# A negated mean in GpSimd's normalised rows, and a new order of the five queues

## The diff under test

VectorE writes a negated mean `nmean` behind every group of statistics. GpSimd's rows then compute (x + nmean) * rstd where they computed (x - mean) * rstd, and its bases use hadd = rstd * nmean, added where rstd * mean was subtracted. The calls of all five queues (SyncE, GpSimd, ScalarE, VectorE, TensorE) come in a new order, and the passing matmul groups have new places and banks; the calls themselves are the same. The diff is cut to the arithmetic, GpSimd's first calls, TensorE's first calls and TensorE's last calls; the rest reorders calls in the same manner.

```diff
@@ tiles
+        nmean = tile(ctx, "nmean", [P, NT])
@@ the passing groups: (what, n, bank), first line of each
-        PASSING = [("context", 0, 7), ("project", 0, 5), ("project", 1, 4), ("xn", 0, 7), ("xn", 1, 5), ("energy", 0, 3),
+        PASSING = [("context", 0, 5), ("project", 0, 7), ("xn", 0, 3), ("energy", 0, 4), ("project", 1, 1), ("context", 1, 0),
...
@@ SyncE, first calls
+            projection(1)
             contexts(0)
-            projection(1)
             projection(0)
             rows(1)
-            gate_value(1)
             rows(2)
             contexts(1)
             rows(3)
+            gate_value(2)
             gate_value(0)
+            gate_value(1)
             gate_value(3)
-            gate_value(2)
...
@@ GpSimd, def rows
-                    g.tensor_scalar(dst[:, t, :], src[:, tt, :], mv[:, tt, 0:1], rstd[:, 0, tt:tt + 1],
-                                    ALU.subtract, ALU.mult).then_inc(done, 1)
+                    g.tensor_scalar(dst[:, t, :], src[:, tt, :], nmean[:, tt:tt + 1], rstd[:, 0, tt:tt + 1],
+                                    ALU.add, ALU.mult).then_inc(done, 1)
@@ GpSimd, def base
-                g.tensor_tensor(hadd[:, tiles(b)], rstd[:, 0, tiles(b)], mv[:, tiles(b), 0], ALU.mult).then_inc(base_step, 1)
+                g.tensor_tensor(hadd[:, tiles(b)], rstd[:, 0, tiles(b)], nmean[:, tiles(b)], ALU.mult).then_inc(base_step, 1)
...
-                    g.tensor_scalar(xb[:, t, :], xa[:, t, :], hfac[:, t:t + 1], hadd[:, t:t + 1], ALU.mult, ALU.subtract).then_inc(base_done, 1)
+                    g.tensor_scalar(xb[:, t, :], xa[:, t, :], hfac[:, t:t + 1], hadd[:, t:t + 1], ALU.mult, ALU.add).then_inc(base_done, 1)
@@ GpSimd, first calls
             rows1(0)
             rows1(1)
             rows1(2)
+            probs1(0)
             rows1(3)
-            probs1(0)
             ternary_sum(0)
+            ternary_sum(1)
             probs1(1)
-            ternary_sum(1)
             probs1(2)
@@ VectorE, def stats
                 dve.wait_ge(mv_done, bn_count[0])
+                v.tensor_scalar(nmean[:, sl], mv[:, sl, 0], -1.0, None, ALU.mult)
@@ TensorE, first calls
             turn_context(0)
             project1(0)
+            rows1(0)
+            energy(0)
             project1(1)
-            rows1(0)
+            turn_context(1)
+            project1(2)
             rows1(1)
-            energy(0)
-            project1(2)
             energy(1)
-            turn_context(1)
             energy(2)
             probs(0)
             weight_sum(0)
-            rows1(2)
             mix(0)
...
@@ TensorE, last calls
             down(4)
             down(5)
             gate4(6)
+            gate4(7)
             up4(6)
-            gate4(7)
+            gate4(8)
             up4(7)
-            gate4(8)
+            up4(8)
             gate4(9)
-            up4(8)
+            gate4(10)
             up4(9)
-            gate4(10)
+            up4(10)
             gate4(11)
-            up4(10)
+            up4(11)
             down(6)
             down(7)
-            up4(11)
             down(8)
```

More of the change, by code:

```diff
@@ new lines, in xattn_ffn_kernel @@
+        PASSING = [("context", 0, 5), ("project", 0, 7), ("xn", 0, 3), ("energy", 0, 4), ("project", 1, 1), ("context", 1, 0),
+                   ("project", 2, 2), ("xn", 1, 4), ("energy", 1, 5), ("energy", 2, 7), ("probs", 0, 1), ("mean", 0, 6),
+                   ("mix", 0, 1), ("project", 3, 2), ("kv", 0, 5), ("xn", 2, 7), ("kv", 1, 1), ("kv", 2, 4), ("probs", 1, 6),
+                   ("kv", 3, 0), ("mix", 1, 7), ("turn", 0, 2), ("probs", 2, 3), ("energy", 3, 5), ("vo", 0, 4), ("turn", 1, 7),
+                   ("mix", 2, 0), ("vo", 1, 7), ("hidden_in", 0, 6), ("xn", 3, 3), ("value", 0, 2), ("gate", 0, 5),
+                   ("gate", 1, 6), ("gate", 2, 0), ("value", 1, 1), ("probs", 3, 4), ("mean", 1, 5), ("vo", 2, 6),
+                   ("value", 2, 1), ("gate", 3, 2), ("value", 3, 4), ("qk", 0, 5), ("qk", 1, 2), ("turn", 2, 1), ("mix", 3, 7),
+                   ("turn", 3, 3), ("turn", 4, 0), ("gate", 4, 6), ("vo", 3, 4), ("gate", 5, 3), ("qk", 2, 1), ("hidden", 0, 0),
+                   ("hidden", 1, 5), ("turn", 5, 6), ("value", 4, 2), ("out", 0, 4), ("out", 1, 0), ("gate", 6, 3),
+                   ("qk", 3, 6), ("gate", 7, 0), ("qk", 4, 4), ("vo", 4, 3), ("turn", 6, 2), ("rows", 0, 5), ("vo", 5, 1),
+                   ("turn", 7, 2), ("value", 5, 3), ("qk", 5, 6), ("vo", 6, 7), ("qk", 6, 5), ("vo", 7, 3), ("value", 6, 4),
+                   ("qk", 7, 7), ("value", 7, 6), ("out", 2, 7), ("out", 3, 7), ("gate", 8, 7), ("rows", 1, 7), ("gate", 9, 7),
+                   ("value", 8, 7), ("gate", 10, 7), ("gate", 11, 7), ("value", 9, 7), ("value", 10, 7), ("value", 11, 7),
+                   ("out", 4, 7), ("out", 5, 7), ("rows", 2, 7), ("gate", 12, 7), ("rows4", 0, 7), ("gate", 13, 7),
+                   ("gate", 14, 7), ("gate", 15, 7), ("value", 12, 7), ("value", 13, 7), ("value", 14, 7), ("value", 15, 7),
[3 rows of a table added]
@@ L388, in _ @@
             raw(0)
+            raw(1)
+            norm_weight()
             raw(2)
-            raw(1)
+            raw(5)
+            raw(3)
             raw(6)
-            raw(3)
-            raw(5)
             raw(4)
+            mask_bytes()
+            raw(8)
             turn_rows(1)
-            raw(8)
             raw(9)
-            mask_bytes()
             raw(7)
+            turn_hidden(2)
             eighth(0)
-            eighth(1)
-            turn_hidden(2)
-            eighth(2)
+            turn_hidden(3)
             turn_rows(2)
-            turn_hidden(3)
-            eighth(3)
             turn_rows(3)
             turn_hidden(4)
+            eighth(1)
             turn_hidden(5)
+            eighth(2)
             turn_hidden(6)
+            scales()
+            eighth(3)
             turn_hidden(7)
-            scales()
             for n in range(NT // 2):
@@ L566, in _ @@
             rows3(0)
+            base(2)
             outputs_split(0)
-            base(2)
             outputs_split(1)
-            outputs_split(2)
             normalise(0, 0)
@@ L631, in _ @@
             eighths_out(6)
+            eighths(7)
             normalise(16, 0)
-            eighths(7)
             normalise(16, 1)
             eighths_out(7)
+            eighths(8)
             normalise(17, 0)
             normalise(17, 1)
-            eighths(8)
+            integers(6)
+            eighths_out(8)
             normalise(18, 0)
             normalise(18, 1)
-            integers(6)
-            eighths_out(8)
+            eighths(9)
+            eighths_out(9)
             normalise(19, 0)
+            integers(7)
@@ L848, in fuse_high @@
                 a.activation(f_hi[:, c % KI, :], fuse[:, c % KI, :], ACT.Copy).then_inc(f_hi_done, 1)
-            context_high(0)
+            projected1(0)
             values_high(0)
-            projected1(0)
+            rows1(0)
+            exps1(0)
+            projected1(1)
+            projected1(2)
             sums(0)
-            projected1(1)
-            rows1(0)
+            sums(1)
+            probs1(0)
+            values_high(1)
+            exps1(1)
             rows1(1)
[L857 to L862, removed]
             exps1(2)
             sums(2)
-            projected1(3)
+            rows1(2)
             turned_kv(0)
@@ L883, in _ @@
             silu_direct(0, 0)
+            silu_direct(0, 1)
+            context_high(0)
+            rows1(3)
+            silu_direct(1, 0)
+            probs1(3)
+            silu_direct(1, 1)
+            fused_queries(0)
             fused_outputs(1)
-            silu_direct(0, 1)
+            turned(2)
             fused_outputs(2)
-            silu_direct(1, 0)
-            turned(2)
-            silu_direct(1, 1)
+            fused_queries(1)
+            rounded(0)
             turned(3)
-            fused_queries(0)
-            rows1(3)
+            rounded(1)
             turned(4)
[L894 to L897, removed]
+            silu_direct(2, 0)
             fused_outputs(3)
-            rounded(1)
-            silu_direct(2, 0)
-            turned(5)
             hidden(0)
             hidden(1)
+            turned(5)
             silu_direct(2, 1)
+            fused_queries(2)
             fused_queries(3)
             silu_direct(3, 0)
+            context_high(1)
+            turned(6)
+            rows3(0)
+            silu_direct(3, 1)
+            fused_queries(4)
             fused_outputs(4)
-            rows3(0)
-            turned(6)
-            silu_direct(3, 1)
             fused_outputs(5)
@@ L1027, in _ @@
             probs(14, 1)
+            queries(17)
             gate_copy(7, 0)
             exps(16, 1)
-            queries(17)
+            gate_copy(7, 1)
+            silu(6)
+            outputs(14)
             probs(15, 0)
-            gate_copy(7, 1)
-            outputs(14)
-            silu(6)
```

(330 more changed lines are left out.)

552 lines of the change are left out of this document (253 added, 299 removed), and 3 rows, old and new, of the table PASSING.

## The program it belongs to

```python
def _layernorm(x, axis=-1, eps=1e-05):
    m = jnp.mean(x, axis=axis, keepdims=True)
    v = jnp.var(x, axis=axis, keepdims=True)
    return (x - m) / jnp.sqrt(v + eps)
...
    # x: (4, 256, 256) f32, ctx_1024: (4, 256, 128) f32, 16 heads of 128 on 8 key/value heads
    x = x + _L0_xattn_ref(_layernorm(x, axis=-1), ctx_1024, L0_xattn_Wq, L0_xattn_bq, L0_xattn_Wk, L0_xattn_bk)
    x = x + _L0_ffn_ref(_layernorm(x, axis=-1), L0_ffn_w_norm, L0_ffn_w_gv, L0_ffn_w_out)   # ternary weights, rounded rows
    x = x + _L1_xattn_ref(_layernorm(x, axis=-1), ctx_1024, mask_BxS2_bf1, L1_xattn_Wq, L1_xattn_Wk, L1_xattn_Wv, L1_xattn_Wo)
    x = x + _L1_ffn_ref(_layernorm(x, axis=-1), L1_ffn_gate_w, L1_ffn_up_w, L1_ffn_down_w,
                        L1_ffn_gate_scale, L1_ffn_up_scale, L1_ffn_down_scale)               # fp8-rounded weights
    return x
```

## Where the time went without the edit

| what | before |
|---|---|
| time, median of 3 runs | 341.55 us (341.51 to 342.88) |
| profiled execution: its own time, its span | 341.42 us, 339.6 us |
| PE busy | 316.8 us (93%) |
| DVE busy | 246.9 us (73%) |
| ACT busy | 236.0 us (69%) |
| POOL (GpSimd) busy | 230.4 us (68%) |
| chain that ended last, by engine | PE 57%, POOL 19%, ACT 9%, issue 7%, DVE 6%, DMA 1% |

### Its profile

The page is one execution under the profiler, slowest core; times in us unless marked ns, Lnnn a source line. Parts: engine busy times, 40 slices in busy tenths (PEclk is TensorE's granted clock), DMA queues, the critical chain, the costliest instruction groups (busy, mean ns, idle before and its releaser), DMA issues.

```text
span 339.6 us, 6606 instructions
## 1 busy us (share of the span) xinstructions
PE 316.8 (93%) x2208; PEld 280.6 (83%) x2208; DVE 246.9 (73%) x708; ACT 236.0 (69%) x543; POOL 230.4 (68%) x316
## 2 busy tenths in 40 slices
PE   3789798799999999999989999999999999999894
PEld 3577386688999898999988889999999989998783
DVE  3587799689897676998856688776746657875475
ACT  3589886676676697986767786846839998862250
POOL 4979654966588895795987856878677268773101
PEclk9799999999999999999999999999999999999998
DMA  7991052004034000011000001020000000000011
GB/s 193 391 377 61 0 147 72 0 2 142 0 101 118 0 18 2 0 32 33 3 1 0 2 2 32 2 48 2 0 2 0 3 1 3 0 2 0 2 62 62
DMA packets 17456, 16.28 MB, mean 48 GB/s; under 512 B 9104, under 2 KB 14864, under 8 KB 17424
## 3 DMA queue, kind: packets, MB, share of 16 engines
q1 hardware_dynamic: 16864, 15.61, 14.9%
q10 hardware_dynamic: 560, 0.26, 0.3%
HBM read 12.85 MB, written 1.05 MB: 41 GB/s over the span
## 4 chain that ended last, share of the span: by engine, by line
PE 57%; POOL 19%; ACT 9%; issue 7%; DVE 6%; DMA 1%; POOLq 0%; DVEq 0%; ACTq 0%
PE pb L1804 37%; POOL xn L442 6%; PE pb L2030 6%; PE pb L2082 5%; POOL sm L516 3%; POOL rstd L436 3%; PE pb L2125 2%; ACT sm L811 2%; PE pb L1879 2%; POOL xb L481 2%; POOL step L522 1%; DMA xa<-in_x 1%; ACT oT_hi L824 1%; PE pb L1971 1%; ACT pT_hi L818 1%
## 5 line engine op out<-in xcount | busy, mean ns | idle before, releaser
L516 POOL TENSOR_SCALAR sm<-sm,srec,mask_all 128x256 f32<-128x256 f32 x128 | 70.1, 561 | 44.7 <-DVE srec L1352 44.6
L811 ACT ACTIVATE sm<-sm,smin 128x256 f32<-128x256 f32 x128 | 63.8, 502 | 10.3 <-DVE smin L1346 9.5
L1346 DVE CUSTOM_DVE_ANT_0 sm<-pb,mask_all 128x256 f32<-128x256 f32 x128 | 48.3, 418 | 5.8 <-PE pb L1804 5.5
L1356 DVE TENSOR_TENSOR pT_lo<-pb,pT_hi 128x512 fp32r<-128x512 f32 x64 | 43.2, 684 | 6.6 <-ACT pT_hi L818 6.2
L818 ACT ACTIVATE pT_hi<-pb 128x512 fp32r<-128x512 f32 x64 | 37.0, 592 | 11.4 <-PE pb L2030 11.1
L1804 PE MATMUL pb<-ctx_hi,q_hi 128*128 128x256 f32 x128 | 38.5, 301 | 0.1
L1804 PE MATMUL pb<-n_hi,oT_hi 128*128 128x256 f32 x128 | 38.5, 301 | 0.0
L1804 PE MATMUL pb<-xT_hi,m_hi 128*128 128x256 f32 x128 | 37.8, 296 | 0.1
L1804 PE MATMUL pb<-xT_lo,m_hi 128*128 128x256 f32 x128 | 36.1, 282 | 0.0
L1804 PE MATMUL pb<-xT_hi,m_lo 128*128 128x256 f32 x128 | 36.1, 282 | 0.0
L2030 PE MATMUL pb<-identf,sm 128*128 128x128 f32 x256 | 35.5, 274 | 0.6 <-POOL sm L516 0.6
(11 more groups left out here) (188 smaller groups left out, 956.4 us busy)
## 6 DMA issues: line engine op xcount, KB each, us to landing
w_raw<-in_w SPq DMA_DIRECT2D x4, 576.0 KB, 4.5
wraw<-in_wgvT SPq DMA_DIRECT2D x4, 512.0 KB, 8.7
wraw<-in_woutT SPq DMA_DIRECT2D x2, 512.0 KB, 10.2
out<-xb SPq DMA_DIRECT2D x4, 256.0 KB, 2.2
xa<-in_x SPq DMA_DIRECT2D x3, 256.0 KB, 7.3
xb<-in_ctxT SPq DMA_DIRECT2D x2, 256.0 KB, 5.4
stage<-in_wk SPq DMA_DIRECT2D x1, 512.0 KB, 11.0
wqo_first<-in_wq SPq DMA_DIRECT2D x1, 512.0 KB, 9.0
```

The source lines that it names most:

```text
L516: g.tensor_scalar(sm[:, n % 2, k, :], sm[:, n % 2, k, :], srec[:, n % 2, k:k + 1], mask_all[:, b, S:S + 1], ALU.mult, ALU.mult).then_inc(n ...
L811: a.activation(sm[:, n % 2, k, :], sm[:, n % 2, k, :], ACT.Exp, bias=smin[:, n % 2, k:k + 1], scale=-1.0, accum_out=ssum[:, n % 2, k:k + 1 ...
L1346: v.tensor_tensor_reduce(out=sm[:, n % 2, k, :], in0=bank(1 + k // 2)[:, (k % 2) * S:(k % 2 + 1) * S], in1=mask_all[:, b, 0:S], scale=1.0, ...
L1356: v.tensor_tensor(pT_lo[:, c, :], bank(3 + c), as_f32(pT_hi[:, c, :]), ALU.subtract).then_inc(pT_lo_done, 1)
```

## Measured

The kernel now needs 2.6% less time.

| what | before | after |
|---|---|---|
| time, median of 4 runs | 341.53 us | 333.09 us (332.43 to 333.53) |
| profiled execution: its own time, its span | 341.42 us, 339.6 us | 332.43 us, 330.6 us |
| PE busy | 316.8 us | 315.7 us |
| POOL busy | 230.4 us | 207.0 us |

The changed kernel is faster: its ratio to the kernel before is 0.9742, with a 95% interval of 0.9713 to 0.9771, or 8.4 us by the medians. The forecast was a gain of 5 us. TensorE's busy time hardly changed, so the gain is idle time of TensorE: 339.6 - 316.8 = 22.8 us before, 330.6 - 315.7 = 14.9 us after.

What follows compares the result with a forecast made beforehand. The prediction took TensorE to bound the kernel, with only its idle 22.8 us to win. Waits for rows 6.2 us, bases and first rows about 1 us, less 1.2 us negated means and 1 us for order, gave 336.5 us (333 to 341).

Steps and rivals of the forecast that it cites:

- the first 60 us: Start of the kernel: one pair of rows gives 1.3 us, bases and rows before the first hidden input about 1 us.
- That subtract is the slow part, and add is not: GpSimd's rows and bases: with add, a row loses 0.67 us of about 1230 ns, a base 0.75 us of 1311 ns.
- That only TensorE's idle time can be won: Whole span: TensorE is busy 316.8 of 339.6 us, so at most its idle 22.8 us can be won.
- The waits for rows of stages three and four: TensorE's later waits for normalised rows: each gives back at most 1.33 us a pair, 4.9 us for four.
- 1.2 us for the negated means: One extra VectorE operation ahead of each chain, about 0.2 us each, costs 1.2 us in all.
- 1 us held back for the new order: Queue order: it may close gaps at the start or give some back, so the gain is discounted by 1 us.
- The sum: Whole kernel: gains at the start and in later waits, less negated means and the order discount, 2.3 + 4.9 - 1.2 - 1.0 = 5.0 us.
- The counter-case: Whole kernel: add as slow as subtract, negated means cost 1.2 us, new order adds 1.5 us waiting: 344 us; slower, chance 0.07.

## Afterwards

### Why the prediction was right in its direction and its cause, and too small in size

The main cause of the gain is that GpSimd's tensor_scalar with a subtract takes 1.23 us for 256 elements of 128 partitions, and with an add 0.56 us, and that some of the 24 rows and 8 bases which use it held up TensorE, in the first 60 us and at later batches of stages three and four. With the arithmetic alone, in the old order of the queues, the kernel took 332.5 us against 341.8 us before it, a ratio of 0.9719; with the new order alone it took 342.7 us, a ratio of 0.9992. The step of the prediction that failed is its price for the first 60 us, 2.3 us: the traces show 4.8 us there.

- **That subtract is the slow part, and add is not.** Right. The prediction read it from two rows of one shape, 1231 ns with a subtract and 561 ns without one. The changed kernel's rows take 563 ns. With the operands of the changed kernel and only the operation put back they took 1242 ns, and the kernel 341.7 us. The Trainium skill, in GPSIMD Engine Reference, section Elementwise — side-by-side cycle accounting, describes GpSimd's arithmetic as a software loop over the elements, where VectorE counts in hardware. Why one operation should take twice as long as its twin in such a loop no run here shows; the traces have the durations alone, 0.56 against 1.23 us.
- **That only TensorE's idle time can be won.** Right. GpSimd lost 230.4 - 207.0 = 23.4 us of busy time, and the span 9.0 us. TensorE's busy time went from 316.8 to 315.7 us, and its idle time from 22.8 to 14.9 us.
- **The waits for rows of stages three and four, priced at 1.33 us a pair and 4.9 us for four of them.** Right as a rule, and added up too high. The four waits were 1.93, 0.72, 1.01 and 1.52 us, so that the rule itself allows 1.33 + 0.72 + 1.01 + 1.33 = 4.4 us. With these sixteen rows alone made fast the kernel lost 4.5 us (3.8 to 5.2), and in the trace with all the arithmetic in the old order the lead grows by 4.4 us behind the start of stage three.
- **The first 60 us, priced at 2.3 us: one pair of rows, 1.3 us, and about 1 us for the bases and rows ahead of the hidden input.** This step failed. With the new arithmetic in the old order the lead when stage three begins is 4.8 us: some 3.7 us from the rows of stage one and 1.3 us from the first pair of bases. The prediction took TensorE's waits one by one and let each give back at most what its own pair of rows lost. But GpSimd ran from 5.98 to 19.80 us without a pause: four times a power and a pair of rows, and then the first probabilities, for which TensorE was also waiting (1.1 us). All eight rows stand in that queue ahead of the probabilities, 8 x 0.67 = 5.3 us of work. With the fast rows GpSimd began 0.35 us later, mostly as its input landed later, and paused once for 1.24 us ahead of the third pair, so 3.8 us came out at the probabilities. The eight rows of stage one, made fast alone, took 3.0 us off the kernel (2.1 to 4.0) and brought the first probabilities 3.1 us forward, where the way of counting of the prediction gives them 1.3 us.
- **1.2 us for the negated means, on VectorE ahead of each chain.** Open. They take 0.21 us each, 3.4 us in all, but the operation behind one starts only some 0.08 us later (at 5.69 us behind a negated mean that starts at 5.61 us). With the subtract put back, the kernel took the ratio 0.9990 with the sixteen extra operations and 0.9992 without them, with intervals that leave room for 1 us. Among executions at a granted clock of 0.996 or more, those with them took 341.7 us in the median and those without 340.3 us, nine and four executions. The two traces show no such difference.
- **1 us held back for the new order.** Nothing speaks against it, and the order gave no gain: with the same arithmetic the old order had the ratio 0.9719 (0.9692 to 0.9745) and the new one 0.9742 (0.9713 to 0.9771), 0.8 us slower, which the intervals don't tell apart. The new order replaces waits rather than removing them: 1.4 us for ScalarE's first projected tile, 0.8 us for the hidden input's transposes and 0.8 us for a weight sum. It also has ScalarE load its tables 20 times in place of 16, 1.28 us each, on an engine that is 73% busy.
- **The sum.** Forecast: 2.3 + 4.9 - 1.2 - 1.0 = 5.0 us. By the two traces of the arithmetic in the old order: 4.8 + 4.4 = 9.2 us, in which whatever the negated means cost is already taken off; less the 0.8 us by which the new order came out slower, this makes the measured 8.4 us. The largest error is 2.5 us at the start; -0.5 us in the later waits lies on the other side.
- **The counter-case, an add as slow as the subtract and 344 us.** It didn't come about. Had the add been slow, the result would have been that of the run with the operation put back, 341.7 us, not 344. The trace of the kernel before already spoke against it, with a multiply and add on 1024 elements in 1116 ns.

The clock is not the main cause: with the subtract put back in the new order the granted clock was 1.00 up to the last microseconds of the profiled execution, and it took 341.6 us. Its share in the gain stays open. In the kernel before TensorE waited 2.25 us at 10.3 us, and the granted clock then stood at 0.50, the 1.2 GHz level, from 13 to 16 us; two groups of four matmuls took 1.92 and 1.82 us there, where the same groups take 1.03 us at the full clock, 1.7 us less in all. With the fast rows in the old order this stretch has the clock at 1.00. Since GpSimd was busy without a pause at that time, and TensorE waited for it again behind the stretch, those 1.7 us were not what set the next event, the first probabilities; what they cost later was not isolated. The Trainium skill, in TensorE: Matmul & The Clock Gate, section What's actually happening, says that the half clock is the default and that activity releases it. This trace agrees in two places: the clock fell behind a wait, and the first four transposes of the span, behind 4.09 us without work, took 1.11 us where four of the same line took 0.60 us at 17.29 us, although the row of the granted clock reads 1.00 for that first stretch.

### What to carry to other kernels

On GpSimd compare operations of one shape before choosing the form of the arithmetic, and look for the candidate operation in the trace at hand: here a per-partition subtract took 1.23 us and the same sum as an add of a negated operand 0.56 us; what the negation cost, between nothing and 1.4 us over the kernel, was not settled. When an engine's queue runs without a pause up to something that the bounding engine waits for, all the work in that stretch counts, not only the operation that the wait names; read the feeding engine's timeline back to its last idle moment and price the whole stretch, less the pauses that its own inputs will then cause. A new order of the queues has to be measured beside the old one with the same arithmetic; here the two can't be told apart. And when two kernels differ by about 1 us, compare executions at like granted clocks: with the old arithmetic in the new order, those at the higher and those at the lower mean clock lay 2.8 us apart.

### What the runs showed of the hardware that was not expected

- The choice between subtract and add in the same GpSimd tensor_scalar changes its time by a factor of 2.2 (1242 against 563 ns for 128x256 with the same operands), both when it is the first operation (rows) and when it is the second (bases, 1221 against 553 ns).
- Drops of TensorE's granted clock to the 1.2 GHz level stood behind short waits, and not behind each of them. In the run with the rows of stage one alone a wait of 1.94 us was followed by 4 us at 0.57 in the mean, while the kernel before had a wait of 1.93 us at the same rows and kept 1.00. With the old arithmetic in the new order, waits of 0.82 and 1.08 us some 2 us apart were followed by 4 us at 0.57, and the same two waits, 0.77 and 1.08 us, in the run with the operation put back were not.
- The same kernel can run in two groups by the clock: the old arithmetic in the new order took 340.3 us at a mean granted clock of 0.997 and about 343 us at 0.991.
